# Keys, values and queries projected straight from x1, with weights composed with layer one

### Which function is being tuned?

```python
x1 = x  + einsum('bct,bcd->bdt', x, W0[cond])
x2 = x1 + x1 @ W1.T + s[a] * (x1 @ A[a].T) @ Bm[a].T   # adapter a per sequence, rank 16
q, k, v = x2 @ Wq.T, x2 @ Wk.T, x2 @ Wv.T              # 8 query heads, 4 key heads of 32
q, k = rope(rms(q) * (1 + gq)), rope(rms(k) * (1 + gk))
# new k and v rows overwrite slots of a paged cache of 16-row blocks, through a block table;
# attention looks back over a window of 128 positions
x3 = x2 + softmax(q @ k_all.T / 16 within the window) @ v_all @ Wo.T
out = x3 + x3 @ W3[e] + b3[e]                          # expert e per sequence
```

### What does the change do?

With the weights read as input-by-output matrices, x2 is x1 (1 + W1) plus the scaled adapter term. So the projection of x2 equals x1 times (1 + W1) Wkv plus the scaled down projection times B Wkv. TensorE now computes these products of weights (`compose`, once for keys and values, once for queries; VectorE adds the identity to W1 as it lies in `nat`), and every tile of a projection takes two matmuls with x1 and one with the adapters' rows. Layer one itself is still needed for the residual: its four parts move behind the projections, one ahead of the loop and three into iterations 0 to 2. ScalarE, no longer VectorE, copies x2 and the turned keys out of PSUM. The rotation angles go from GpSimd to VectorE, the search for key rows is put ahead of the norms of the keys, and GpSimd gathers eight sequences ahead of the loop where it gathered four. A long diff, cut to its core:

```diff
-FIRST = 4
+FIRST = 8
...
-            for b in range(FIRST):
+            write_window(2, 4)
+            for b in range(B4):
...
-                while nxt < min(B, n + AHEAD, 2 * n + FIRST + 2):
+                while nxt < min(B, n + AHEAD):
...
+            keep(4, WkvT[:, :, :], square(1))
+            keep(4, BKV[:, :], bank[3][:, 0:D])
...
+            def keep_x2(k):
+                act.wait_ge(s_l1, k + 1)
+                act.copy(x2T[:, k % 2, 512 * (k // 2):512 * (k // 2) + 512], bank[(0, 7)[k % 2]][:, :]).then_inc(s_x2, 1)
...
+            keep_kv(0)
+            keep_kv(1)
+            permute(2)
+            root_k(0)
+            keep_kv(2)
+            permute(3)
+            keep_kv(3)
+            act.wait_ge(s_cst0, 16)
+            distances(0)
+            keep(5, WqT[:, :, :, :].rearrange("p k s c -> p k (s c)"), square(0))
+            keep(5, BQ[:, :], bank[5][:, 0:D])
+            root_k(1)
+            permute(4)
+            keep_qn(0)
+            distances(1)
+            keep_qn(1)
+            root_q(0)
+            permute(5)
+            keep(6, W1T[:, :, :], square(1))
+            keep(7, BT[:, :], bank[2][:, 0:D])
+            keep(8, WoT[:, :, :], bank[3][:, :].rearrange("p (c o) -> p c o", c=2))
+            keep_qn(2)
+            keep_qn(3)
+            root_q(1)
...
+            def keep_ka(g):
+
+                act.wait_ge(s_kt, 2 * g + 1)
+                if g >= 2:
+                    act.wait_ge(s_sc, 2 * B4 * (g - 1))
+                act.copy(KT[:, g % 2, :, 0:P], bank[1][:, :].rearrange("p (b r) -> p b r", b=B4)).then_inc(s_kta, 1)
...
+                if n < 3:
+                    keep_x2(n + 1)
+                if n % B4 == 1 and n // B4 + 1 < NT:
+                    keep_ka(n // B4 + 1)
...
+            dve.wait_ge(s_w1, 16)
+            dve.wait_ge(s_cst, 16)
+            for oc in range(KC):
+                w_ = nat[:, oc, 0, oc * P:(oc + 1) * P]
+                tt(w_, w_, ident, ALU.add).then_inc(s_w1i, 1)
...
-            residual(3)
-            for h in range(2):
-                for part in (SUMS, BY_ROOT, COS, SIN, ADD):
-                    k_part[h][part]()
+            k_part[0][SUMS]()
             dve.wait_ge(s_nrow, 1)
...
+            for part in (BY_ROOT, COS, SIN, ADD):
+                k_part[0][part]()
+            k_part[1][SUMS]()
             dve.wait_ge(s_rowT, 1)
             ts(rowA[:, :], bank[7][:, 200:200 + B], 1.0, None, ALU.subtract).then_inc(s_rowi, 1)
             for q in range(B4):
                 ts(rowB[T * q:T * q + T, :], bank[7][0:KB, 240:240 + B].rearrange("p (n b) -> p n b", b=B4)[:, :, q],
                    1.0, None, ALU.subtract).then_inc(s_rowi, 1)
+            for part in (BY_ROOT, COS, SIN, ADD):
+                k_part[1][part]()
...
-            keep_k(0)
...
+            def compose(j, at, src):
+
+                for dc in range(KC):
+                    for oc in range(KC):
+                        mm(bank[j][:, dc * D:(dc + 1) * D], nat[:, oc, 0, dc * P:(dc + 1) * P], src(oc),
+                           start=(oc == 0), stop=(oc == KC - 1))
+                for oc in range(KC):
+                    i_ = mm(bank[at][:, 0:D], natB[:, oc, :], src(oc), start=(oc == 0), stop=(oc == KC - 1))
+                i_.then_inc(s_wt, 1)
+
             def layer1(k):
                 oc, h = k % 2, k // 2
-                o = bank[(5, 6, 4, 0)[k]]
+                if k == 0:
+                    pe.wait_ge(s_wtA, 10)
+                if k < 2:
+                    pe.wait_ge(s_qk, NT)
+                else:
+                    pe.wait_ge(s_x2, k - 1)
+                o = bank[(0, 7)[k % 2]]
                 for kc in range(KC):
                     mm(o[:, :], W1T[:, kc, oc * P:(oc + 1) * P], x1T[:, kc, 512 * h:512 * h + 512], start=(kc == 0), stop=False)
-                pe.wait_ge(s_xas, h + 1)
                 mm(o[:, :], BT[:, oc * P:(oc + 1) * P], xaT[:, 512 * h:512 * h + 512], start=False, stop=True).then_inc(s_l1, 1)
 
-            def project_kv(h):
-                pe.wait_ge(s_x2, 2 * (h + 1))
-                pe.wait_ge(s_xas, h + 1)
-                for t in range(4 * h, 4 * h + 4):
+            def project_kv(i):
+
+                if i % 2 == 0:
+                    pe.wait_ge(s_xas, i // 2 + 1)
+                for t in (2 * i, 2 * i + 1):
+                    o = bank[1 + i][:, (t % 2) * D:(t % 2) * D + D]
                     for kc in range(KC):
-                        i_ = mm(bank[1 + t // 2][:, (t % 2) * D:(t % 2) * D + D], x2T[:, kc, t * P:(t + 1) * P], WkvT[:, kc, :],
-                                start=(kc == 0), stop=(kc == KC - 1))
-                    if t % 2:
-                        i_.then_inc(s_kvp, 1)
+                        mm(o, x1T[:, kc, t * P:(t + 1) * P], WkvT[:, kc, :], start=(kc == 0), stop=False)
+                    i_ = mm(o, xaT[:, t * P:(t + 1) * P], BKV[:, :], start=False, stop=True)
+                i_.then_inc(s_kvp, 1)
 
             def project_q(i):
-                if i == 2:
-                    pe.wait_ge(s_x2, 4)
+
+                if i == 0:
+                    pe.wait_ge(s_wtA, 8)
                 if i == 3:
                     pe.wait_ge(s_rowi, 5)
                 for t in (2 * i, 2 * i + 1):
+                    o = bank[(5, 6, 0, 7)[i]][:, (t % 2) * D:(t % 2) * D + D]
                     for kc in range(KC):
-                        i_ = mm(bank[(5, 6, 0, 7)[i]][:, (t % 2) * D:(t % 2) * D + D], x2T[:, kc, t * P:(t + 1) * P],
-                                WqT[:, kc, :, :].rearrange("p s c -> p (s c)"), start=(kc == 0), stop=(kc == KC - 1))
+                        mm(o, x1T[:, kc, t * P:(t + 1) * P], WqT[:, kc, :, :].rearrange("p s c -> p (s c)"), start=(kc == 0), stop=False)
+                    i_ = mm(o, xaT[:, t * P:(t + 1) * P], BQ[:, :], start=False, stop=True)
                 i_.then_inc(s_qp, 1)
 
-            turn_square(0, nat, 0, [(s_w1, 16)])
-            mix_down(0)
+            def turn_rows():
+
+                pe.wait_ge(s_rowf, 1)
+                tr(bank[7][:, 200:200 + B], rows[:, 1, 0:P], ident[0:B, 0:B])
+                tr(bank[7][0:KB, 240:240 + B], rows[:, 1, P:KEYS], ident[0:B, 0:B]).then_inc(s_rowT, 1)
+
             pe.wait_ge(s_ab, 48)
             for kc in range(KC):
-                tr(bank[1][:, kc * P:(kc + 1) * P], natA[:, kc * P:(kc + 1) * P], ident)
-            for oc in range(KC):
-                i_ = tr(bank[1][:, D + oc * P:D + (oc + 1) * P], natB[:, oc, :], ident)
+                i_ = tr(bank[3][:, kc * P:(kc + 1) * P], natA[:, kc * P:(kc + 1) * P], ident)
             i_.then_inc(s_wt, 1)
+            turn_square(0, nat, 2, [(s_kvw, 32)])
+            turn_square(2, nat, 1, [(s_qw, 16)])
+            mix_down(0)
             mix_down(1)
-            turn_square(2, nat, 2, [(s_kvw, 32)])
-            turn_square(3, nat, 1, [(s_qw, 16)])
+            pe.wait_ge(s_w1i, KC)
+            pe.wait_ge(s_wtA, 2)
+            compose(1, 3, lambda oc: WkvT[:, oc, :])
             down(0)
             down(1)
             broadcast_blocks()
-            layer1(0)
+            pe.wait_ge(s_wtA, 6)
+            project_kv(0)
             count_overwrites()
-            layer1(1)
-            layer1(2)
-            layer1(3)
-            project_kv(0)
+            project_kv(1)
             find_new_rows()
-            project_kv(1)
+            project_kv(2)
+            project_kv(3)
+            pe.wait_ge(s_xas, 2)
+            pe.wait_ge(s_x1A, 4)
+            compose(0, 5, lambda oc: WqT[:, oc, :, :].rearrange("p s c -> p (s c)"))
+            turn_rows()
             project_q(0)
             project_q(1)
-            project_q(2)
             pe.wait_ge(s_kvk, NT)
+            turn_square(1, nat, 0, [])
+            for oc in range(KC):
+                i_ = tr(bank[2][:, oc * P:(oc + 1) * P], natB[:, oc, :], ident)
+            i_.then_inc(s_wt, 1)
             pe.wait_ge(s_wop, KC)
             for s in range(GS):
                 for oc in range(KC):
@@ -1049,9 +1105,7 @@
                     i_ = tr(bank[3][:, c0:c0 + P],
                             wo_s[:, oc, s * KV:(s + 1) * KV], ident)
             i_.then_inc(s_wt, 1)
-            pe.wait_ge(s_rowf, 1)
-            tr(bank[7][:, 200:200 + B], rows[:, 1, 0:P], ident[0:B, 0:B])
-            tr(bank[7][0:KB, 240:240 + B], rows[:, 1, P:KEYS], ident[0:B, 0:B]).then_inc(s_rowT, 1)
+            project_q(2)
             project_q(3)
...
             turn_q(0)
             turn_q(1)
+            layer1(0)
             turn_ka(0)
             turn_kb(0)
             scores(0)
             for n in range(B + TAIL):
                 if n + 1 < B:
                     scores(n + 1)
+                if n < 3:
+                    layer1(n + 1)
                 if n % B4 == 1 and n // B4 + 1 < NT:
                     turn_ka(n // B4 + 1)
                 if n % B4 == 2 and n // B4 + 1 < NT:
```

(141 more changed lines are left out.)

17 lines of the change are left out of this document (1 added, 16 removed).

### What does the profiler show before the change?

The page is one execution under the profiler, slowest core; times in us unless marked ns, Lnnn a source line. Parts: engine busy times, 40 slices in busy tenths (PEclk is TensorE's granted clock), DMA queues, the critical chain, the costliest instruction groups (busy, mean ns, idle before and its releaser), DMA issues.

```text
span 187.5 us, 4024 instructions
## 1 busy us (share of the span) xinstructions
PE 136.0 (73%) x1310; PEld 87.7 (47%) x1310; DVE 102.9 (55%) x384; ACT 84.6 (45%) x260; POOL 83.1 (44%) x119
## 2 busy tenths in 40 slices
PE   0207859999991826755469579979878898999974
PEld 0107725448880524322135256646454464757751
DVE  0899006251788993199265145464585586976120
ACT  0221193973384416535229256355475283862200
POOL 3377898100000777038888627438368150323000
PEclk9999988999999555555556955887999999999999
DMA  4966999663033229966531310237337254555662
GB/s 114 315 197 231 423 428 430 283 280 168 0 114 112 56 84 336 323 184 204 166 109 56 108 35 28 87 115 179 130 123 229 100 168 117 154 169 148 190 165 82
DMA packets 21726, 32.55 MB, mean 174 GB/s; under 512 B 5162, under 2 KB 18730, under 8 KB 20682
## 3 DMA queue, kind: packets, MB, share of 16 engines
q1 hardware_dynamic: 15536, 19.76, 31.9%
q0 software_dynamic: 2960, 11.67, 17.6%
q10 hardware_dynamic: 3210, 0.87, 2.2%
HBM read 23.91 MB, written 8.39 MB: 172 GB/s over the span
## 4 chain that ended last, share of the span: by engine, by line
PE 55%; issue 13%; DVE 12%; POOL 10%; DMA 3%; ACT 2%; another core or an unknown queue 2%; SPq 0%; DVEq 0%; POOLq 0%
PE bank L1103 7%; POOL kvA L473 7%; PE bank L1119 6%; PE bank L1162 6%; PE bank L1149 5%; PE bank L1136 4%; PE bank L1003 4%; PE bank L994 4%; PE bank L959 4%; PE bank L967 3%; PE bank L1157 3%; POOL kvB L461 2%; DMA lens_i<-in_itok_B 2%; PE bank L1137 2%
## 5 line engine op out<-in xcount | busy, mean ns | idle before, releaser
L644 ACT ACTIVATE pr<-S,nb 128x160 f32<-128x160 f32 x64 | 26.9, 424 | 25.7 <-DVE nb L900 24.8
L1103 PE MATMUL bank<-KT,QT 32*64 32x160 f32 x256 | 26.7, 393 | 12.3 <-DVE nb L900 10.9
L498 POOL TENSOR_TENSOR prB<-pr,ri 128x64 f32<-128x64 f32 x32 | 9.6, 299 | 33.4 <-DVE ri L885 33.2
L630 ACT COPY PTA<-bank 128x256 f32<-128x256 f32 x32 | 11.9, 373 | 25.8 <-PE bank L1119 17.8
L1103 PEld LDWEIGHTS bank<-KT,QT 32*64 32x64 f32 x256 | 11.2, 160 | 23.0 <-DVE nb L900 15.6
L900 DVE CUSTOM_DVE_ANT_0 S<-bank,mask 128x160 f32<-128x160 f32 x64 | 18.1, 317 | 6.5 <-PE bank L1103 4.6
L889 DVE TENSOR_SCALAR pr<-pr,ri 128x128 f32<-128x128 f32 x64 | 20.7, 377 | 1.1
L473 POOL DMA_INDIRECT kvA<-kv_rows,rowA x16 | 17.8, 1111 | 4.4 <-issue 4.4
L461 POOL DMA_INDIRECT kvB<-kv_rows,rowB x4 | 5.0, 1256 | 28.6 <-DVE rowB L863 28.0
L877 DVE COPY KT<-bank 128x512 f32<-128x512 f32 x8 | 5.5, 691 | 21.9 <-PE bank L1079 17.6
L473 POOL DMA_INDIRECT blkp<-kv_rows,rowA x16 | 15.7, 982 | 3.1 <-issue 2.2
(11 more groups left out here) (185 smaller groups left out, 282.1 us busy)
## 6 DMA issues: line engine op xcount, KB each, us to landing
We<-in_L_cond_W SPq DMA_DIRECT2D x16, 256.0 KB, 2.9
kvn<-in_L_cond_W SPq DMA_DIRECT2D x16, 256.0 KB
kv_rows<-blkp SPq DMA_DIRECT2D x1, 2048.0 KB, 7.5
kv_rows<-blk SPq DMA_DIRECT2D x1, 2048.0 KB, 6.2
kv_rows<-blkp SPq DMA_DIRECT2D x4, 512.0 KB
xin<-in_x SPq DMA_DIRECT2D x2, 512.0 KB
kv_rows<-kvn SPq DMA_DIRECT2D x2, 512.0 KB, 2.8
be<-in_L_cond_b SPq DMA_DIRECT2D x32, 32.0 KB
```

Of the source, the lines that this page charges most:

```text
L630: act.copy(dst, bank[5 + seq % 2][:, 0:2 * P].rearrange("p (u r) -> p u r", u=2)).then_inc(s_pts, 1)
L644: act.activation(pr[:, n // B4 % 2, u, n % B4, :], S[:, n % 2, u, :], ACT.Exp, bias=nb[:, n % 4, u:u + 1], scale=-1.0, accum_out=rs[:, n % ...
L1103: i_ = mm(bank[2 + i % 3][GS * T * k:GS * T * k + GS * T, 0:KEYS], QT[h, g, j, :], KT[h, g % 2, j, :], start=True, stop=True)
```

### What were the times without the change?

| What | Before |
|---|---|
| median of 3 runs | 188.52 us (187.29 to 188.92) |
| the profiled execution | 189.41 us, of which the span shown is 187.5 us |
| TensorE matmul busy | 136.0 us (73%), 1310 instructions |
| VectorE busy | 102.9 us (55%) |
| ScalarE busy | 84.6 us (45%) |
| GpSimd busy | 83.1 us (44%) |
| mean granted TensorE clock | 0.844 of full speed |
| the chain that ended last, by engine | PE 55%, issue 13%, DVE 12%, POOL 10% |

### What happened to the run time?

New time over old: 0.9048, so faster.

The changed kernel takes 170.22 us (median of 4, 169.17 to 172.03) against 187.91 us for the kernel before on the same chip (median of 4, 186.22 to 188.92): ratio 0.9048, 95% interval 0.8943 to 0.9153. The ratios leave out slow executions, while the medians and the profiles (one execution each, here one of 172.03 us with a span of 170.2 us) may hold them, so a ratio can differ from that of the medians beside it.

What follows compares the result with a forecast made beforehand. The prediction took a chain up to the first scores, about 74 us, then TensorE from mid-loop, as the bounds. It summed 6 us saved, 3 paid and 3 won to about 6 us: 182.5 us, range 175 to 189.5 us.

Steps and rivals of the forecast that it cites:

- Layer one off the chain: Ahead of the loop: layer one's 10.5 us go, composition (2.7 us) and adapter terms (3.6 us) come; keys and values about 4 us earlier.
- The gathers 6 to 9 us earlier: Ahead of the loop: with the row search no longer behind all key norms, gathers start 6 to 9 us before 61.6 us.
- First scores some 6 us earlier: Start of the loop: queries gain less, behind 6.3 us of composition and adapter terms; first scores some 6 us before 73.83 us.
- In the loop, 3 us paid and 3 us won: In the loop: layer one costs 3 us net of gaps; deeper gathers and an earlier clock rise give back 3 us.
- Layer one mostly hidden: Early loop: half or more of the 8 us for three parts of layer one disappears in TensorE's gaps.
- Deeper gathers and a clock that rises sooner, 2 to 4 us: In the loop: a deeper run of gathers and a sooner clock rise give back 2 to 4 us.
- The other side: Late queries hold the loop's start; half-clock layer one delays first scores, lengthens the loop 5 us: 193 us; slower, chance 0.15.

### Why the prediction had the direction and missed the size

Forecast were 182.5 us, in a range of 175 to 189.5 us; measured 170.22 us. The front gained what was forecast or somewhat more. The loop gained some 10 us where nothing was forecast, and the main cause is one detail of the change: the copies of turned keys went from VectorE to ScalarE.

**Main cause, shown.** In the kernel before, VectorE copied each group's turned keys out of PSUM, at a place in its program where TensorE had not yet turned them. It stood there 17.6 us in all, over seven waits; in the group looked at, scores that it should have masked lay ready behind the copy. TensorE in turn waited 10.9 us for masked scores. With the copies on ScalarE and nothing else changed the kernel before took 177.76 us instead of 188.32 us (ratio 0.9526, some 9 to 11 us less). With the copies back on VectorE the changed kernel took 181.82 us, some 12 us more than its 170.22 us (ratio to the kernel before 0.9752 instead of 0.9048). It is the place in the program more than the load: with VectorE still copying, but just after the next masked scores, the kernel before took 181.18 us against 188.68 us (ratio 0.9621), and VectorE's waits for the copy fell to 7.6 us, TensorE's for masked scores to 3.4 us. What the move to ScalarE gave beyond that may be the load (8 x 0.69 us) or the 7.6 us of wait that were left; the intervals of the two ratios overlap, and this was not separated.

The Trainium skill, "PSUM — Partial Sum Buffer", section "Engine vs sequencer instructions", calls the queues of ScalarE and VectorE strict first-in, first-out. The trace agrees: scores ready at 120.81 us were masked at 122.77 us, behind a copy whose source came late.

**Layer one off the chain: right, the size too small.** Forecast was that keys and values would end 4 us earlier; they ended 8.4 us earlier, at 42.5 us. The sum charged 2.7 us for the first composition of weights. It did take that long, from 18.01 to 20.77 us, but TensorE had to wait for x1 until 24.03 us anyway. The projections also began 1.6 us ahead of where layer one had begun.

**The gathers 6 to 9 us earlier: right number, by luck.** They began at 53.11 us instead of 61.58 us. The forecast took 4 us of this from the earlier keys and values and the rest from the search for key rows, which no longer waits behind the norms. In these profiles the keys and values gave all of it: from their end to the first gather it was 10.7 us before (50.92 to 61.58 us) and 10.6 us after (42.50 to 53.11 us). What released the first gather afterwards was no longer the search but the write of the new keys. The new place of the search alone, in the kernel before, moved the first gather by 0.8 us only, again to the write of the new keys, and left the time at 189.14 us against 188.68 us.

**First scores some 6 us earlier: right in direction, rather small.** They came at 66.70 us instead of 73.83 us. In the profiles of three kernels with the same front they came at 62.96 to 64.35 us, 9.5 to 10.9 us earlier than before. The forecast's chain up to them ran through the gathers. TensorE's longest wait just ahead of them was for the rotated queries instead, 3.83 us before and 2.56 us after.

**In the loop, 3 us paid and 3 us won: the step that failed.** Here the forecast weighed layer one in the loop against gaps, gathers and clock, and came out at nothing. The loop from the first scores to the end went from 113.7 to 103.5 us. The forecast mentioned that VectorE loses the copies of keys, but counted this as room for layer one only, by busy time; it gave the move no term of its own, and it was worth some 9 to 11 us alone. With the copies back on VectorE and all else changed the loop took 114.8 us, about as long as before, and the kernel 181.82 us, near the 182.5 us of the forecast. The forecast also took 17.3 of 20 us busy on TensorE for the limit of the later loop. Of the missing 2.7 us, 1.5 were two waits for masked scores, and with nothing but the copies moved to ScalarE TensorE was busy 19.5 us in the same stretch, as in the changed kernel.

**Layer one mostly hidden: right as far as shown.** Its three parts in the loop cost little: with 7/8 of their columns left out, some 5.9 us at full clock, the kernel took 167.82 us (ratio to the kernel before 0.8996, against 0.9048 with them; the intervals overlap). The mean clock was lower without them, 0.897 to 0.918 against 0.920 to 0.949, and what that took back was not measured.

**Deeper gathers and a clock that rises sooner, 2 to 4 us: not borne out.** With the old depth of gathers the changed kernel took 169.36 us, the same within the intervals. The clock did not carry the gain by itself: a run with the copies back on VectorE had a mean granted clock of 0.942 and took 179.66 us, and a run of the kernel before with the copies on ScalarE had 0.849 and its loop still took 106.5 us.

**The other side** was a late loop because of late queries, with layer one at half clock, 193 us. The queries were not late: TensorE turned them at 60.33 us instead of 68.96 us. The clock was still full from 68 to 80 us, where the three parts of layer one lay.

Whether the parts add up is open. By the medians the copies alone gave 10.6 us and everything else 188.32 - 181.82 = 6.5 us, 17.1 us of some 18. By the ratios they gave 4.7% and 2.5% of 9.5%, and the 2.3% between, some 4 us, are about as much as the intervals allow. That the share of everything else comes from the composed weights is argued from the earlier first scores and from the two parts that gave nothing (row order, gather depth). The composed weights alone were not run, nor the moves of the rotation angles to VectorE and of the x2 copies to ScalarE. TensorE's waits for gathered keys, 4.2 us in the loop before, are gone after, with the old depth of gathers too; what they were worth was not run by itself.

### What carries over to other kernels?

Read the waits of the engines that are not the limit. Here an engine at 55% busy, which stood in front of one late input, held back what was behind it in its program, and the engine called the limit then waited for that. Moving one such instruction, to another engine or a few instructions later, can be worth more than taking work off the critical chain. And before pricing added work, look whether it falls into a wait that is there anyway.

### What did the runs show of the hardware?

- The same copy of a 128x512 float32 tile from PSUM took 0.69 us on VectorE and 0.59 us on ScalarE, so moving it did not lengthen it.
- The clock was lower with less work in a gap. With layer one in the loop the mean granted clock was 0.920 to 0.949 in four runs, and the profile has 1.00 from 60 to 80 us. With most of it left out the mean was 0.897 to 0.918 in four runs, and the profile has 0.50, the lower level of 1.2 GHz, from 70 to 80 us, after TensorE had stood still from 67.4 to 70.2 us. That profile also has 0.50 from about 58 to 61 us, ahead of any difference in the work, so one profile does not show what made the clock fall.
